# First weight tiles made once, loads and stacks reordered, constants apart, two units without a projection ahead of the loop

### What does this kernel compute?

```python
Q = _split_heads(query @ Wq.T + bq, B, LQ)
K = _split_heads(key @ Wk.T + bk, B, LK)
V = _split_heads(value @ Wv.T + bv, B, LK)
scores = jnp.einsum('bhqd,bhkd->bhqk', Q, K) / np.sqrt(HD)
scores = jnp.where(mask[:, None, :, :] == 0, jnp.float32(-1000000000.0), scores)
attn = jax.nn.softmax(scores, axis=-1)
ctx = jnp.einsum('bhqk,bhkd->bhqd', attn, V)
ctx = ctx.transpose(0, 2, 1, 3).reshape(B, LQ, H)
out = ctx @ Wo.T + bo
x = out + query
mu = jnp.mean(x, axis=-1, keepdims=True)
var = jnp.mean(jnp.square(x - mu), axis=-1, keepdims=True)
return (x - mu) / jnp.sqrt(var + EPS) * ln_g + ln_b
```

### What does the change do?

- The Q and K weight tiles of sequence 0 are written into the buffers from which the scratch is stored, so that they are split once; the separate splits of whole Wq and Wk go. The scratch is stored in units -2 and 0 and not -1 and 2.
- The first quarter of the columns of Wk and of Wq is loaded ahead, the rest after the inputs; Wv and three of the four mask tiles are loaded after the first stacks.
- VectorE and no longer GpSimd splits the first input tiles. ScalarE and GpSimd split Wv, not VectorE, and GpSimd fills the rows of minus ones.
- Stacks of groups 0 to 2 are loaded earlier. `hi_half` gives the first eight tiles two buffers for the high part, the second one in the last value tile.
- The constants come in three lots: the column biases early, `bo` in unit 3, and `ln_g` and `ln_b` in unit 9; the widened value bias is made in unit -7.
- Units -5 and -4 have no projection tile. The last two Q and K tiles of sequence 0 move two units later, and its value tiles from units -3 to 0 to units -1 to 2.
- Nine matmuls on filled data run ahead of everything, and the repeated matmuls later in the opening are 8 and no longer 29.

```diff
@@ -37,7 +37,8 @@
 MADE = 2 * NG
-AWAKE = {-12: 9, -10: 4, -9: 4, -8: 4, -7: 4, -6: 4}
+DUMMIES = 9
+AWAKE = {-10: 2, -6: 6}
 KEPT = 4
@@ -56,6 +57,8 @@
     FIRST_SLOT = {4: ("O", -1, 3), 5: ("K", 1, 0), 6: ("Q", 1, 0)}
+    EARLY = {-5: None, -4: None, -3: ("Q", 0, 3), -2: ("K", 0, 3), -1: ("V", 0, 0),
+             0: ("V", 0, 1), 1: ("V", 0, 2), 2: ("V", 0, 3)}
     FIRST_CASTS = {-15: ((0, 0), (0, 1)), -14: ((0, 2), (0, 3)), -13: ((1, 0), (1, 1)),
...
@@ -175,6 +180,12 @@
+def hi_place(i):
+
+
+    return (i % 2, i // 2) if i < MADE else (0, i - MADE // 2)
+
+
 def xattn_program(nc, x, xT, cT, mask, WqT, WkT, WvT, WoT, bq, bk, bv, bo, ln_g, ln_b, out):
...
@@ -285,28 +300,35 @@
-        def landing(use, t):
+        def landing(use, t, seq=1):
             if use < 2:
                 return (c_raw, x_raw)[use][:, t]
+            if seq == 0:
+                return total[:, t].bitcast(INT32)
             return mask_raw[t % 2][:, 2 + t // 2].bitcast(INT32)
         wk_raw = probs[:, 0].rearrange("p t (n c) -> p t n c", n=NG)
         wq_raw = probs[:, 1].rearrange("p t (n c) -> p t n c", n=NG)
         def by_tile(t):
-            return t.rearrange("p n (t c) -> p t n c", t=NK).bitcast(FP32R)
+            return t.rearrange("p n (t c) -> p t n c", t=NK)
+
+        first_weights = {"Q": (by_tile(ctx_hi[:, :, :]), by_tile(ctx_lo[:, :, :])),
+                         "K": (by_tile(wo_hi[:, :, :]), by_tile(wo_lo[:, :, :]))}
         def make_weights(eng, ops, tile):
+            kind, _, n = tile
             i = PLAN.qk[tile]
-            src = (wq_raw if tile[0] == "Q" else wk_raw)[:, :, tile[2]]
-            if i >= WS:
-                eng.wait_ge(proj_done, PLAN.no[PLAN.qk_list[i - WS]] + 1)
+            src = (wq_raw if kind == "Q" else wk_raw)[:, :, n]
+            hi, lo = (part[:, :, n] for part in first_weights[kind])
             if i:
                 eng.wait_ge(first_lo, i)
-            ops.tensor_copy(w_tile[:, i % WS, 0], src).then_inc(first_hi, 1)
+            ops.tensor_copy(hi, src).then_inc(first_hi, 1)
             eng.wait_ge(first_hi, i + 1)
-            ops.tensor_tensor(w_tile[:, i % WS, 1], src, w_tile[:, i % WS, 0].bitcast(FP32),
-                              ALU.subtract).then_inc(first_lo, 1)
+            ops.tensor_tensor(lo, src, hi.bitcast(FP32), ALU.subtract).then_inc(first_lo, 1)
+
+        def hi_half(i):
+            return (qk_hi[:, :], v[:, VS - 1].bitcast(FP32R))[hi_place(i)[0]]
...
@@ -371,14 +393,16 @@
-            load_weight(WkT, probs[:, 0], wk_loaded)
+            first, others = slice(0, P), slice(P, H)
+            load_weight(WkT, probs[:, 0], wk_first, first)
             load_input(0, 0)
-            load_weight(WqT, probs[:, 1], wq_loaded)
+            load_weight(WqT, probs[:, 1], wq_first, first)
             load_input(0, 1)
-            for dst, src in ((bk_s, bk), (bq_s, bq)):
-                sp.dma_start(dst[:, :], src).then_inc(qk_bias_loaded, FULL)
-            load_weight(WvT, probs[:, 2], wv_loaded)
-            load_input(0, 2)
+            for dst, src in ((bk_s, bk), (bq_s, bq), (bv_s, bv)):
+                sp.dma_start(dst[:, :], src).then_inc(col_bias_loaded, FULL)
+            load_weight(WqT, probs[:, 1], wq_loaded, others)
+            load_weight(WkT, probs[:, 0], wk_loaded, others)
+            load_input(0, 2, (0,))
...
@@ -424,34 +449,47 @@
             for y in range(START, END):
-                if PLAN.stack_group(y) and y >= 0:
+                if PLAN.stack_group(y) and y >= 4:
                     stack("Q", PLAN.stack_group(y))
                 if PLAN.max_group(y) is not None:
                     store_maxes(PLAN.max_group(y))
+                    if y < 0:
+                        load_maxes(PLAN.max_group(y))
                 tile = PLAN.tile(y + 1)
-                if tile and tile[0] in "QK":
+                if tile and tile[0] in "QK" and y != 4:
                     load_weights(tile, 0)
                 tile = PLAN.tile(y - 1)
                 if tile and tile[0] in "QK":
                     keep_halves(tile)
-                    if PLAN.qk[tile] < 2:
-                        stack(tile[0], 0)
+                    if tile == ("Q", 0, 0):
+                        stack("K", 0)
+                        stack("Q", 0)
+                        load_input(0, 2, (1, 2, 3))
+                        load_weight(WvT, probs[:, 2], wv_loaded)
+                    if tile == ("K", 0, 1):
+                        stack("Q", 1)
+                        stack("K", 1)
+                if y == -4:
+                    stack("K", 2)
+                    stack("Q", 2)
                 tile = PLAN.tile(y + 1)
-                if tile and tile[0] in "QK":
+                if tile and tile[0] in "QK" and y != 4:
                     load_weights(tile, 1)
-                if PLAN.stack_group(y) and y < 0:
-                    stack("Q", PLAN.stack_group(y))
-                if PLAN.max_group(y) is not None:
+                if PLAN.max_group(y) is not None and y >= 0:
                     load_maxes(PLAN.max_group(y))
                 seq, at = y // UPS + 1, y % UPS
                 if at == 7 and 0 < seq < NB:
                     load_input(seq, 2, (0, 1))
-                if PLAN.stack_group(y + 1):
+                if y == 3:
+                    load_weights(PLAN.tile(5), 0)
+                    load_weights(PLAN.tile(5), 1)
+                if PLAN.stack_group(y + 1) and y >= 3:
                     stack("K", PLAN.stack_group(y + 1))
-                if y == -1:
-                    scratch(1, (total[:, :, :], rows[:, :, :]), wq_split, wq_scratch)
-                if y == 2:
-                    scratch(0, (ctx_hi[:, :].bitcast(FP32), ctx_lo[:, :].bitcast(FP32)), wk_split,
+                if y == -2:
+                    scratch(1, (ctx_hi[:, :, :].bitcast(FP32), ctx_lo[:, :, :].bitcast(FP32)),
+                            wq_scratch)
+                if y == 0:
+                    scratch(0, (wo_hi[:, :, :].bitcast(FP32), wo_lo[:, :, :].bitcast(FP32)),
                             wk_scratch)
@@ -462,8 +500,12 @@
                 if y == 3:
+                    sp.wait_ge(wk_scratch, 2 * FULL)
                     load_weight(WoT, wo_raw[:, :, :], wo_loaded)
-                    for dst, src in ((bv_s, bv), (bo_all, bo), (g_all, ln_g), (b_all, ln_b)):
+                    sp.dma_start(bo_all[:, :], bo).then_inc(bo_loaded, FULL)
+                if y == 9:
+                    sp.wait_ge(bv_wo, 1)
+                    for dst, src in ((g_all, ln_g), (b_all, ln_b)):
                         sp.dma_start(dst[:, :], src).then_inc(consts_loaded, FULL)
...
@@ -605,10 +648,12 @@
                     inverse_deviation(NC * (y // UPS) - 1, slice(3, 4))
-                if y == -3:
-                    low_weights(wq_raw, by_tile(total[:, :, :]), by_tile(rows[:, :, :]), wq_split)
-                if y == -2:
-                    low_weights(wk_raw, by_tile(ctx_hi[:, :]), by_tile(ctx_lo[:, :]), wk_split)
+                if y == -4:
+                    low_weights(probs[:, 2], wv_hi[:, :, :], wv_lo[:, :, :], wv_split)
+                    pool.wait_ge(wv_split, 2)
+                    nc.gpsimd.memset(k_stack[3 * D:3 * D + 2, :, :].bitcast(FP32),
+                                     -1.0).then_inc(minus_ones, 1)
+                    pool.wait_ge(minus_ones, 1)
                 if y == 12:
...
@@ -743,14 +792,9 @@
                         round_ctx(PLAN.first_group(y + 1))
-                if y == -4:
-                    act.wait_ge(wq_scaled, 1)
-                    act.wait_ge(consts_made, 7)
-                    nc.scalar.copy(by_tile(total[:, :, :]), wq_raw).then_inc(wq_split, 1)
-                if y == -3:
-                    act.wait_ge(wk_loaded, FULL)
-                    act.wait_ge(bias_ready, NC)
-                    nc.scalar.copy(by_tile(ctx_hi[:, :]), wk_raw).then_inc(wk_split, 1)
+                if y == -5:
+                    act.wait_ge(wv_loaded, FULL)
+                    nc.scalar.copy(wv_hi[:, :, :], probs[:, 2]).then_inc(wv_split, 1)
                 if y == 7:
@@ -775,39 +819,44 @@
-            def split(src, hi, lo, done):
-                nc.vector.tensor_copy(hi, src).then_inc(done, 1)
-                dve.wait_ge(done, 1)
-                nc.vector.tensor_tensor(lo, src, hi.bitcast(FP32), ALU.subtract).then_inc(done, 1)
-
-            nc.vector.memset(k_stack[3 * D:3 * D + 2, :, :].bitcast(FP32),
-                             -1.0).then_inc(minus_ones, 1)
-            dve.wait_ge(wk_loaded, FULL)
+            def split_first(use, t):
+                hi, lo = ((c_hi, c_lo), (x_hi, x_lo))[use]
+                dve.wait_ge(hi_split, use * NK + t + 1)
+                nc.vector.tensor_tensor(lo[:, t], landing(use, t), hi[:, t].bitcast(FP32),
+                                        ALU.subtract).then_inc(first_split, 1)
+
+            nc.vector.memset(q_stack[:, 0].bitcast(FP32), 1.0).then_inc(filled, 1)
```

(125 more changed lines are left out.)

### What did one profiled run look like?

One profiled execution on the slowest core, in us unless ns is written; L12 is line 12 of the kernel. 1 busy time (PEld: TensorE's weight loads), 2 busy tenths in 40 slices (PEclk: granted clock), 3 DMA queues, 4 the chain that ended last, 5 costly groups with the idle time before them and its releaser, 6 DMA issues.

```text
span 1657.0 us, 25827 instructions
## 1 busy us (share of the span) xinstructions
PE 1599.7 (97%) x7997; PEld 1027.0 (62%) x7997; DVE 1182.2 (71%) x2863; ACT 1343.7 (81%) x1551; POOL 1395.6 (84%) x870
## 2 busy tenths in 40 slices
PE   7889999999999999999999999999999999999976
PEld 5546666666666666666666666666666666666633
DVE  6547777767767677776767777776776767677775
ACT  3568888887988889888887988889798888888773
POOL 5566889898898989899898888989899898989854
PEclk9989999999999999999999999999999999999989
DMA  7887576775866767686775867677587676768411
GB/s 254 234 229 227 149 237 198 210 222 156 241 188 209 220 173 238 160 247 184 211 222 172 240 166 235 198 210 222 159 242 193 216 207 185 234 161 245 122 29 64
DMA packets 197481, 327.60 MB, mean 198 GB/s; under 512 B 39264, under 2 KB 39264, under 8 KB 197344
## 3 DMA queue, kind: packets, MB, share of 16 engines
q1 hardware_dynamic: 197344, 325.94, 68.2%
HBM read 236.72 MB, written 89.13 MB: 197 GB/s over the span
## 4 chain that ended last, share of the span: by engine, by line
PE 84%; DMA 6%; DVE 3%; ACT 3%; issue 2%; POOL 2%; SPq 0%; DVEq 0%; ACTq 0%; POOLq 0%
PE proj_bank L1205 40%; PE ctx_bank L1109 13%; PE ring L1077 13%; PE exp_banks L1093 13%; DMA stack_scratch<-qk_hi 4%; PE ring L1130 2%; PE ring L1139 1%; ACT probs L677 1%; DVE ring L825 1%; ACT qk_hi L698 1%; DMA b_all<-ln_b_dram 1%; DVE qk_lo L869 1%; POOL total L521 1%; PE ctx_bank L1205 0%; POOL c_lo L499 0%
## 5 line engine op out<-in xcount | busy, mean ns | idle before, releaser
L825 DVE CUSTOM_DVE_ANT_0 ring<-ring,bias 128x512 f32<-128x512 f32 x1024 | 690.4, 711 | 312.9 <-PE ring L1077 312.0
L677 ACT ACTIVATE probs<-exp_banks 128x1024 f32<-128x1024 f32 x512 | 524.3, 1024 | 217.5 <-PE exp_banks L1093 213.1
L648 ACT CAST exp_banks<-biasT 128x1024 f32<-128x1024 bf16 x507 | 515.6, 1017 | 23.5 <-ACT probs L677 0.4
L1077 PE MATMUL ring<-k_stack,q_stack 96*128 96x512 f32 x1024 | 332.9, 402 | 14.1 <-DVE maxes L825 6.0
L1093 PE MATMUL exp_banks<-q_stack,k_stack 98*128 98x512 f32 x1024 | 327.7, 402 | 6.9 <-DVE exp_banks L916 5.9
L529 POOL TENSOR_TENSOR total<-total,probs 128x1024 f32<-128x1024 f32 x124 | 294.8, 2401 | 9.7 <-ACT probs L677 0.9
L521 POOL TENSOR_TENSOR total<-total,probs 128x2048 f32<-128x2048 f32 x62 | 285.9, 4612 | 13.9 <-ACT probs L677 5.3
L521 POOL TENSOR_TENSOR total<-probs 128x2048 f32<-128x2048 f32 x62 | 285.4, 4603 | 0.0
L1109 PE MATMUL ctx_bank<-probs,v 128*32 128x512 f32 x2048 | 276.2, 612 | 4.1 <-DVE recipT L897 4.1
L1077 PEld LDWEIGHTS ring<-k_stack,q_stack 96*128 96x128 f32 x1024 | 194.9, 191 | 74.8 <-DVE maxes L825 21.3
L1093 PEld LDWEIGHTS exp_banks<-q_stack,k_stack 98*128 98x128 f32 x1024 | 193.7, 190 | 60.2 <-DVE exp_banks L916 7.5
(11 more groups left out here) (137 smaller groups left out, 2262.0 us busy)
## 6 DMA issues: line engine op xcount, KB each, us to landing
w_tile<-w_scratch SPq DMA_DIRECT2D x240, 256.0 KB, 3.3
k_stack<-stack_scratch SPq DMA_DIRECT2D x192, 256.0 KB, 4.7
q_stack<-stack_scratch SPq DMA_DIRECT2D x192, 256.0 KB, 6.7
stack_scratch<-qk_hi SPq DMA_DIRECT2D x128, 256.0 KB, 2.6
stack_scratch<-qk_lo SPq DMA_DIRECT2D x128, 256.0 KB, 2.9
c_raw<-cT_dram SPq DMA_DIRECT2D x64, 256.0 KB, 4.0
x_raw<-xT_dram SPq DMA_DIRECT2D x64, 256.0 KB, 4.7
mask_raw<-mask_dram SPq DMA_DIRECT2D x64, 256.0 KB, 5.4
```

The source lines that it names most:

```text
L648: nc.scalar.copy(exp_banks[:, 2 - 2 * wave:4 - 2 * wave, :], biasT[:, kc:kc + 1, :].to_broadcast([P, 2, L])).then_inc(seeded, 1)
L677: nc.scalar.activation(probs[:, u % PS, 2 - 2 * wave:4 - 2 * wave, :], exp_banks[:, 2 - 2 * wave:4 - 2 * wave, :], ACT.Exp).then_inc(exps, 1)
L825: nc.vector.tensor_tensor_reduce(out=ring[:, n % 2], in0=ring[:, n % 2], in1=bias[:, c], scale=1.0, scalar=LOWEST, op0=ALU.subtract, op1=A ...
L1077: nc.tensor.matmul(ring[:, n % 2], q_stack[0:3 * D, at, c * P:(c + 1) * P], k_stack[0:3 * D, at, :], start=True, stop=True).then_inc(ring_ ...
```

### What were the times without the change?

| | before |
|---|---|
| median of 3 runs | 1657.27 us |
| lowest and highest | 1654.45 and 1658.64 us |
| the profiled execution's own time, and its span | 1658.74 us, 1657.0 us |
| TensorE (PE) busy | 1599.7 us, 97% of the span |
| GpSimd (POOL) busy | 1395.6 us, 84% |
| ScalarE (ACT) busy | 1343.7 us, 81% |
| VectorE (DVE) busy | 1182.2 us, 71% |

### What was predicted before the run?

The prediction took TensorE to set the loop's time, so the opening's gain should reach the end almost whole: 5 + 1 + 8 = 14 us off 1657.3 gives 1643 us, range 1630 to 1653.

### Faster or slower?

New time over old: 1.003, so close to no change.

The changed kernel takes 1660.65 us as a median of 20 runs (1657.88 to 1666.05), the kernel before 1657.07 (1652.02 to 1659.07) beside it: a ratio of 1.003, 95% interval 1.0022 to 1.0037. It is slower, by some 5 us by the ratio and by 3.6 us between the medians, where 14 us less was forecast.

A forecast was written before the change was run, and what follows sets the result against it.

The forecast's parts named there:

- The loop keeps its pace, so the opening decides: Loop from unit 8 to the end: stays at 1534 us, 6.2 us a unit, so the opening's gain reaches the end almost whole.
- First scores 5 us earlier: Opening up to the first scores: VectorE takes over GpSimd's two low-part splits, about 5 us less.
- Unit 0 a further 1 us earlier: From first scores to unit 0, 30.05 us before: two value tiles leave, GpSimd's new work stays, 1 us less.
- the strongest way to the other side: Opening: GpSimd's value-weight work keeps unit 0 no earlier, value tiles add 5.6 us to stalled units, 1663 us; slower given 0.07.
- Units 0 to 7 take 8 us less: Units 0 to 7, 59.8 us before: earlier bias constants and stacks outweigh the value tiles moved in, 8 us less.
- the sum: Whole opening: gains up to the first scores, up to unit 0 and in units 0 to 7, 5 + 1 + 8 = 14 us.

### Why was the prediction wrong?

The main cause of the measured 1.003 is that the change put two waits into the one queue that issues all DMAs; with both taken out the changed kernel ran at 0.9959, 12 us less, and was faster than the kernel before. One wait: the value tiles of sequence 0 were moved two units later, and the load of the next sequence's context, which waits for the last of them, stood early in the queue. It held the store of the row maxima, which were ready, by 10.6 us, and all that follows in the queue. With this load put behind the maxima the kernel ran at 1.0, 5 us less; with the tiles put back to their earlier units at 0.9963, 11 us less; and these moves of tiles alone slowed the kernel before to 1.0101. The other wait: the store of split Wq was put ahead of the load of the next x. With it put behind, the changed kernel ran at 0.9977, 9 us less. These differences are good to some 2 to 4 us, so they do not say which of the two waits cost more.

- **The loop keeps its pace, so the opening decides: held.** From unit 8 to the end took 1534.4 us before and 1533.5 after. In the profiles of the six other kernels, whose loop is the same, it took 1533.2 to 1539.1, so the start of unit 8 in one profile tells the end to some 6 us only.
- **First scores 5 us earlier: held, 4.3.** VectorE splits the first inputs in 2.7 and 2.5 us, where GpSimd took 6.5 and 5.8.
- **Unit 0 a further 1 us earlier: held, 1.2.** VectorE did wait 3.01 us for GpSimd, which split the value weights and filled the minus ones first, as the strongest way to the other side had it; with this, from first scores to unit 0 took 28.9 us and not 30.1.
- **Units 0 to 7 take 8 us less: failed.** In the profiles they took 72.7 us, 12.8 more than the 59.8 of before. What was forecast there did come: VectorE no longer stands for the bias constants, from unit 5 to unit 6 it took 5.8 us for 14.6, and the gap of 3.40 us in unit 2 is gone. But the sum asked only what the moved items cost TensorE, and not who waits for them or stands behind them in the queue, and put those waits at nothing. Three gaps came in: 7.90 us ahead of unit 1, for the x that ScalarE casts ahead of the first exponential; 6.99 us ahead of unit 4, for the maxima behind the context load; and 4.21 us in unit 6, for a stack of Q parts that stood behind the same load; its last transfer took 14.9 us to land, just before TensorE went on.
- **The strongest way to the other side, 1663 us: near the measured 1660.65 by luck.** It named unit 0 no earlier, and it came 5.5 us earlier; and it named 5.6 us for the value tiles' matmuls. With the tiles put back units 1 to 3 were 3.2 us shorter, while units 3 to 4, where the maxima were held, were 7.7 us shorter.

The gap ahead of unit 1 lay in the queue's order. With the x load ahead of the stores one of its four transfers took 3.35 us from issue to landing, in the chain of waits; behind 2 MB of stores it took 7.97. The Trainium skill, "DMA: Bandwidth & Descriptors", section "Queues, rings and completion order", says that each DMA engine takes a ring's descriptors in ring order; the two times agree.

TensorE's granted clock was lower in the changed kernel's opening: a mean of 0.79 of full speed from 40 to 60 us, between its two levels of 1.2 and 2.4 GHz, where it had been 1.00, all at 2.4 GHz. In the 20 us ahead of that TensorE had been busy for 15.5 us, where it had been busy for 18.7. It did not decide the outcome: with the store of split Wq alone put behind the x load it was 0.83 in that stretch, and the changed kernel was 9 us faster. There it was 1.00 from 60 to 80 us, where it had been 0.83, so a part of the 9 us can be the clock's. What the clock costs by itself was not tried.

Taking out the two waits did not give the forecast 14 us either. With Wq's store behind the x load and the context load behind the maxima the kernel ran at 0.9959, some 7 us below the kernel before; with the tiles put back to their earlier units and Wq's store behind x at 0.9943, some 9 us below. In this last kernel GpSimd's sums of the probabilities of group 0, 13.8 us back to back, end last ahead of unit 5, and TensorE idles 2.32 us for them; what they cost was not tried.

### What carries over to other kernels?

Where one queue issues all transfers in program order, a transfer that waits for a result also delays every transfer behind it. Before a result is moved later, look up which transfers wait for it, at which place of the queue they stand and what stands behind them; move the transfer along with the result. And a bulk store put ahead of a load is paid by whoever waits for the load, even an engine that only passes it on its way to something urgent.

### What was not expected of the hardware?

Issuing a load can itself take longer: the four loads of x, 256 KB each, took the queue 2.00 us to issue in the kernel before, 1.92 with the Wq store behind them, and 5.16 where 2 MB of stores had been issued just ahead (4.92 with the same order of queue and the value tiles put back).

A single late wait cost more than its own gap. With the tiles alone moved two units later in the kernel before, unit 4 came 9.65 us later and unit 8 12.7 us later; the constants behind that wait in the queue landed 13.5 us later.
